# Four-layer graph network on one core: the first layer's preparation in sixteen staggered phases, with node halves in partition halves

### Which function is being tuned?

```python
x = layernorm(x + L0_gnn(x, H, adj, ...))      # layer 0; layers 1 to 3 follow and are unchanged

def _L0_gnn_ref(x, H, adj, nhid, W, W_ind, a_node, a_gn, a_ge, fcW, fcb, av):   # x: (8, 1024, 64), H: (1024, 64)
    h = x @ W
    maskEN = H.T
    s = jax.nn.leaky_relu(h @ a_node, 0.2)
    logits = jnp.where(maskEN[None, :, :] > 0, s[:, None, :], NEG)
    alpha = jax.nn.softmax(logits, axis=-1)
    agg = jnp.einsum('ben,bnf->bef', alpha, h)
    beta = jax.nn.sigmoid((h @ a_gn)[:, None, :] + (agg @ a_ge)[:, :, None])
    all_he = beta[..., None] * h[:, None, :, :] + (1.0 - beta[..., None]) * agg[:, :, None, :]
    deg = jnp.maximum(adj.sum(-1), 1.0)[:, None]
    industry = jnp.einsum('nm,bmf->bnf', adj / deg, x @ W_ind)
    all_he = jax.nn.elu(all_he)
    he = jax.nn.elu(agg)
    def attn_scores(f):
        return jnp.tanh(f @ fcW + fcb) @ av
    se = attn_scores(he)
    logits2 = jnp.where(H[None, :, :] > 0, se[:, None, :], NEG)
    coefs1 = jax.nn.softmax(logits2, axis=-1)
    g = jnp.einsum('bne,benf->bnf', coefs1, all_he)
    pair = jnp.stack([industry, g], axis=2)
    coefs2 = jax.nn.softmax(attn_scores(pair), axis=-1)
    return jnp.einsum('bnk,bnkf->bnf', coefs2, pair)
```

### What does the change do?

`l0_prepare` is unrolled into 16 phases; batch b is 5 phases behind batch b-1, and up to four batches (lanes) are in flight. Nodes 0 to 511 lie in partitions 0 to 63 and nodes 512 to 1023 in partitions 64 to 127, so tiles are [128, 512], and maxima and sums of the two halves are swapped and joined. Each projection is two products of 512 columns, one on each half of the array's rows. The projection of h by node tiles is gone: alpha is applied to x itself (`gather`) and W0 after it (`agg`). The low part of beta is computed on GpSimd, and both parts reach BS by DMA. The subtraction of the maximum and the scaling of the coefficients are on VectorE, as before. The weights, the masks and x (2 MB) are loaded at the end of `l0_industry`, ahead of its store of the adjacency; x stays in tile X, and x transposed in the tile gP, which `l0_edges` overwrites later. SEL and SUM are built by GpSimd at the start of `l0_prepare`. The diff, cut (new copies, waits and tiles of the same kind are left out):

```diff
@@ l0_prepare @@
-def l0_prepare(nc, w, X, st):
...
+def l0_prepare(nc, w, X, st, SEL, SUM):
...
+    PHASES, LAG, LANES = 16, 5, 4
+    Q = NT // 2
...
+        xP = st["xP"]
...
+        lg_ = lanes("lg", [P, HALF])
+        al_ = lanes("al", [P, HALF])
...
-        pro = {k: m.sem("l0_" + k) for k in ("avec", "L_ps", "masks", "avb")}
+        cT_ = lanes("cT", [P, HALF])
+        bt_ = lanes("bt", [P, HALF])
+        hi_ = lanes("bhi", [P, HALF], F16)
+        lo_ = lanes("blo", [P, HALF], F16)
+        psN_ = [m.ps(f"psNd{l}", [P, HALF]) for l in range(LANES)]
+        psG_ = [m.ps(f"psGt{i}", [P, HALF]) for i in range(2)]
+        psH = m.ps("psHt", [P, N])
...
+        def flow(steps):
+            for time in range(PHASES + LAG * (B - 1)):
+                for b in range(B):
+                    for step in steps.get(time - LAG * b, ()):
+                        step(b, b % LANES)
...
+                def move_hi(b, l):
+                    sp.wait_ge(S["beta_hi"], b + 1)
+                    for h in range(2):
+                        sp.dma_start(st["BS"][0:E, b, cols(h, HALF)], hi_[l][part(h), :]).then_inc(hi_moved[l], 16)
...
+                flow({12: (move_hi,), 13: (move_lo,), 15: (store_c,)})
...
+            @block.gpsimd
+            def _(pool):
+                pool.memset(SEL[:, :, :], 0.0).then_inc(pro["sel"], 1)
+                pool.memset(SUM[:, :], 0.0).then_inc(pro["sel"], 1)
+                pool.wait_ge(pro["sel"], 2)
+                for k in range(2):
+                    pool.affine_select(out=SEL[:, :, :], in_=SEL[:, :, :], compare_op=ALU.not_equal, fill=1.0 / SPLIT,
+                                       base=-E * k, pattern=[[-1, E], [0, D]], channel_multiplier=1).then_inc(pro["sel"], 1)
...
+                def beta_low(b, l):
+                    pool.wait_ge(S["beta_hi"], b + 1)
...
+                    pool.tensor_tensor(out=lo_[l][:, :], in0=bt_[l][:, :], in1=hi_[l][:, :], op=ALU.subtract)\
+                        .then_inc(S["beta_lo"], 1)
+
+                flow({13: (beta_low,)})
...
+                def mask_nodes(b, l):
...
                     dve.tensor_tensor_reduce(out=al_[l][:, :], in0=lg_[l][:, :], in1=hT_neg[:, :], scale=1.0,
...
+                                             scalar=LOWEST, op0=ALU.add, op1=ALU.max, accum_out=s[:, 0:1])\
                         .then_inc(S["masked"], 1)
...
+                    for h in range(2):
+                        dve.tensor_copy(s[part(h), 1:2], s[part(1 - h), 0:1]).then_inc(S["mswap"], 1)
+                    dve.wait_ge(S["mswap"], 2 * b + 2)
+                    dve.tensor_scalar(out=s[:, 2:3], in0=s[:, 0:1], scalar1=s[:, 1:2], scalar2=-1.0,
+                                      op0=ALU.max, op1=ALU.mult).then_inc(S["nmax"], 1)
...
+                    dve.tensor_copy(hi_[l][:, :], bt_[l][:, :]).then_inc(S["beta_hi"], 1)
...
+                def coef_sub(b, l):
+                    co = co_[l][:, :, :, :].rearrange("p t h e -> p (t h) e")
+                    dve.wait_ge(S["c_max"], b + 1)
+                    dve.tensor_tensor(out=co, in0=co, in1=cst_[l][:, 0, :].unsqueeze(2).broadcast_to([P, NT, E]),
+                                       op=ALU.subtract).then_inc(S["c_sub"], 1)
+
...
+                flow({1: (lrelu, mask_nodes), 4: (alpha,), 7: (copy_u,), 8: (copy_agg,), 9: (edge_elu,),
+                      11: (coef_logits, coef_sub), 12: (beta,), 14: (coef_sum, coef_scale)})
...
+                    act.activation(al_[l][:, :], al_[l][:, :], ACT.Exp, bias=s[:, 2:3], accum_out=s[:, 3:4])\
                         .then_inc(S["alpha_exp"], 1)
...
+                    for h in range(2):
+                        act.activation(s[part(h), 4:5], s[part(1 - h), 3:4], ACT.Copy).then_inc(S["sswap"], 1)
...
+                flow({1: (slope,), 3: (alpha,), 4: (copy_ht,), 6: (copy_alpha,), 9: (edge_exp,), 10: (edge_tanh, spread_agg),
+                      11: (beta,), 13: (coef_exp,), 15: (copy_coefs,)})
...
+                def nodes(b, l):
...
+                    for h in range(2):
+                        last = pe.matmul(psN_[l][part(h), :], Lnode[part(h), 0:E], xP[part(h), b, :], start=True, stop=True)
+                    last.then_inc(S["nodes_ps"], 1)
...
-                def project_h(b, l):
-                    pe.wait_ge(S["ht_copied"], b + 1)
-                    for t in range(NT):
-                        last = pe.matmul(psP_[l][:, cols(t)], xb_[l][:, cols(t)], W2[:, :], start=True, stop=True)
-                    last.then_inc(S["projected_c"], 1)
...
+                    if b:
+                        pe.wait_ge(S["ht"], b)
+                    for h in range(2):
+                        last = pe.matmul(psH[:, cols(h, HALF)], W2[part(h), :], xP[part(h), b, :], start=True, stop=True)
+                    last.then_inc(S["ht_ps"], 1)
...
                 def alpha(b, l):
...
+                    for t in range(Q):
+                        last = pe.transpose(psN_[l][:, cols(t)], al_[l][:, cols(t)], ident[:, :])
                     last.then_inc(S["alphaT_ps"], 1)
...
-                def agg(b, l):
+                def gather(b, l):
                     pe.wait_ge(S["alphaT"], b + 1)
                     for t in range(NT):
...
+                        last = pe.matmul(psN_[l][0:D, 0:E], X[:, t, b, :], alT_[l][:, t % Q, t // Q, :],
                                          start=(t == 0), stop=(t == NT - 1))
...
+                def agg(b, l):
+                    pe.wait_ge(S["u"], b + 1)
+                    pe.matmul(psN_[l][:, E:2 * E], W2[0:D, :], uT_[l][:, :], start=True, stop=True).then_inc(S["agg_ps"], 1)
...
+                def project_gate(b, l):
...
+                    for h in range(2):
+                        last = pe.matmul(psG_[b % 2][part(h), :], Lgate[part(h), 0:E], xP[part(h), b, :],
+                                         start=True, stop=True)
+                    last.then_inc(S["gate_ps"], 1)
...
                 def coefs(b, l):
...
+                    for t in range(Q):
+                        last = pe.transpose(psN_[l][:, cols(t)], co_[l][:, t, :, :].rearrange("p h e -> p (h e)"), ident[:, :])
                     last.then_inc(S["cT_ps"], 1)
...
+                flow({0: (nodes,), 2: (project_ht,), 5: (alpha,), 7: (gather,), 8: (agg, project_gate), 10: (edge,),
+                      11: (edge_score,), 15: (coefs,)})
...
@@ l0_industry @@
+                later = [(X[:, :, :, :], w["x"]), (st["WT2"][:, 0:D], w["W0T"]), (st["WT2"][:, D:P], w["W0T"]),
+                         (st["wvec"][:, 0:1], w["a_node"]), (st["wvec"][:, 1:2], w["a_gn"]), (st["wvec"][:, 2:3], w["a_ge"]),
+                         (st["fcb"][:, :], w["fcb"]), (st["av"][:, 0:1], w["av"])]
+                for h in range(2):
+                    rows = slice(D * h, D * h + D)
+                    later += [(st["W2"][rows, 0:D], w["W0"]), (st["W2"][rows, D:P], w["W0"]), (st["fcW"][rows, :], w["fcW"]),
+                              (st["hT_neg"][rows, :], w["HT"][:, cols(h, HALF)]),
+                              (st["h_neg"][:, :, h, :], w["H"][:, cols(h, NT // 2), :])]
+                for dst, src in later:
+                    sp.dma_start(dst, src).then_inc(later_loaded, 16)
+                sp.wait_ge(later_loaded, 16 * len(later))
                 sp.wait_ge(adj_cast, NT)
                 sp.dma_start(w["adjT16"].rearrange("p (t n) -> p t n", n=N), adjH[:, :, :]).then_inc(adj_stored, 16)
...
@@ l0_edges @@
-                pool.memset(SEL[:, :, :], 0.0).then_inc(sel, 1)
-                pool.memset(SUM[:, :], 0.0).then_inc(sel, 1)
-                pool.wait_ge(sel, 2)
-                for k in range(2):
-                    pool.affine_select(out=SEL[:, :, :], in_=SEL[:, :, :], compare_op=ALU.not_equal, fill=1.0 / SPLIT,
-                                       base=-E * k, pattern=[[-1, E], [0, D]], channel_multiplier=1).then_inc(sel, 1)
...
-                pe.wait_ge(sel, 6)
...
```

More of the change, by code:

```diff
@@ L235, in l0_prepare @@
         avb = m.sb("avb", [P, P])
[L237 to L244, removed]
-        small_ = lanes("small0", [P, 8])
-        agT_ = lanes("agT", [P, 2, E])
-        ex_ = lanes("ex", [P, E])
-        he_ = lanes("he", [P, E])
+        W2, WT2, wvec, hT_neg, h_neg = (st[k] for k in ("W2", "WT2", "wvec", "hT_neg", "h_neg"))
@@ L249, in l0_prepare, with lanes @@
+        xP = st["xP"]
+        def lanes(name, shape, dt=F32):
+            return [m.sb(f"{name}{l}", shape, dt) for l in range(LANES)]
+        lg_ = lanes("lg", [P, HALF])
+        al_ = lanes("al", [P, HALF])
+        small_ = lanes("small0", [P, 8])
+        alT_ = lanes("alT", [P, Q, 2, E])
+        uT_ = lanes("uT", [D, E])
+        agT_ = lanes("agT", [P, E])
+        ex_ = lanes("ex", [D, E])
+        he_ = lanes("he", [D, E])
         Tse_ = lanes("Tse", [P, E])
+        co_ = lanes("co", [P, Q, 2, E])
@@ L250, in l0_prepare @@
         cst_ = lanes("cst", [P, 2, NT])
[L251 to L269, removed]
@@ L274, in l0_prepare @@
```

(192 more changed lines are left out.)

151 lines of the change are left out of this document (52 added, 99 removed).

### What did one profiled run look like?

How to read it: one execution, slowest core, us unless ns; L and a number is a source line. 1 busy time by engine, 2 the same in 40 slices (tenths; PEclk the granted TensorE clock), 3 DMA queues, 4 the chain that set the end, 5 groups by cost and what they waited for, 6 DMA issues and landing times. The chain is left out here.

```text
span 3312.4 us, 57523 instructions
## 1 busy us (share of the span) xinstructions
PE 2728.8 (82%) x14804; PEld 1429.1 (43%) x14804; DVE 2513.7 (76%) x4260; ACT 2368.3 (71%) x2971; POOL 2008.5 (61%) x1068
## 2 busy tenths in 40 slices
PE   7884666666675899999999999999996885986995
PEld 5561111111143555555555555555553553544553
DVE  4356999999967788888888888888885997334666
ACT  1335888888845888888888888888884774223765
POOL 1005999999964777777777777777772001003655
PEclk9566999999986999999999999999997997995998
DMA  4104878877723999999999999999994000000000
GB/s 153 36 19 114 210 209 208 210 207 210 211 75 61 181 184 185 184 185 184 184 185 184 184 185 184 184 185 184 184 181 75 1 0 28 1 1 16 10 1 26
DMA packets 1142387, 431.33 MB, mean 130 GB/s; under 512 B 1104433, under 2 KB 1105585, under 8 KB 1141169
## 3 DMA queue, kind: packets, MB, share of 16 engines
q1 hardware_dynamic: 1142320, 430.50, 61.4%
HBM read 153.51 MB, written 6.29 MB: 48 GB/s over the span
## 5 line engine op out<-in xcount | busy, mean ns | idle before, releaser
L1322 POOL TENSOR_TENSOR Ln<-Z,Hn 128x1024 f16<-128x1024 f32 x512 | 1093.0, 2135 | 343.8 <-ACT Hn L1482 340.7
L1531 DVE CUSTOM_DVE_ANT_0 Z<-psS,neg 128x1024 f32<-128x1024 f32 x512 | 625.5, 1222 | 172.3 <-PE psS L1367 142.8
L1472 ACT ACTIVATE Z<-Z,nb,TS 128x1024 f32<-128x1024 f32 x512 | 630.5, 1232 | 123.0 <-DVE nb L1541 121.3
L802 POOL TENSOR_TENSOR X<-elu,cc 128x1024 f32<-128x1024 f32 x256 | 612.5, 2425 | 34.2 <-DVE elu L864 13.3
L1482 ACT ACTIVATE Hn<-Z 128x1024 f16<-128x1024 f32 x512 | 541.2, 1057 | 53.6 <-ACT Z L1472 40.8
L1367 PE MATMUL psS<-XT,GT 128*128 (+1 forms) x2048 | 529.2, 381 | 4.3 <-DVE mx L1531 1.6
L1383 PE MATMUL psAtt<-EH,XP 128*128 128x512 f16 x1024 | 390.8, 382 | 49.0 <-DMA EL<-Ln 46.3
L1384 PE MATMUL psAtt<-EL,XP 128*128 128x512 f16 x1024 | 390.1, 381 | 0.0
L885 ACT ACTIVATE elu<-v,aggP 128x1024 f32<-128x1024 f32 x256 | 294.3, 1149 | 90.2 <-DVE v L856 82.8
L819 PE MATMUL psB<-BS,SEL 128*128 (+1 forms) x512 | 162.5, 401 | 233.6 <-DVE v L856 215.2
L856 DVE SCALAR_TENSOR_TENSOR v<-hT,aggP,psB 128x1024 f32<-128x1024 f32 x256 | 325.7, 1272 | 25.6 <-PE psB L819 25.2
(11 more groups left out here) (322 smaller groups left out, 4694.3 us busy)
## 6 DMA issues: line engine op xcount, KB each, us to landing
cc<-coef_rows SPq DMA_DIRECT2D x512, 256.0 KB, 4.1
EH<-Hn SPq DMA_TRANSPOSE x512, 3.3
EL<-Ln SPq DMA_TRANSPOSE x512, 3.3
adjT<-in_adjT SPq DMA_DIRECT2D x4, 1024.0 KB, 15.4
adjn<-in_adj SPq DMA_DIRECT2D x8, 512.0 KB, 4.0
xTi<-in_xT SPq DMA_DIRECT2D x4, 512.0 KB, 8.0
adjT<-adjH SPq DMA_DIRECT2D x1, 2048.0 KB
xT_batch<-in_xT SPq DMA_DIRECT2D x8, 256.0 KB, 3.6
```

Of the source, the lines that this page charges most:

```text
L802: pool.tensor_tensor(out=y[:, k, :], in0=el[:, k, :], in1=cc[:, k, :], op=ALU.mult)\
L1322: pool.tensor_tensor(out=Ln[:, r, :], in0=Z[:, r, :], in1=Hn[:, r, :], op=ALU.subtract)\
L1472: act.activation(Z[:, r, :], Z[:, r, :], ACT.Exp, bias=nb[:, r:r + 1], scale=TS[q][:, 0:1], accum_out=rs[q][:, t:t + 1]).then_inc(S["exps" ...
L1531: dve.tensor_tensor_reduce(out=Z[:, r, :], in0=psS[t % 2][:, :], in1=neg[:, t, :], scale=1.0, scalar=LOWEST, op0=ALU.add, op1=ALU.max, acc ...
```

### How fast was the old version?

| | us |
|---|---|
| time, median of 3 (3311.74 to 3314.08) | 3312.1 |
| time of the profiled execution | 3314.36 |
| its span | 3312.4 |
| TensorE matmul busy in the span | 2728.8 |
| VectorE busy | 2513.7 |
| ScalarE busy | 2368.3 |
| GpSimd busy | 2008.5 |

### What was predicted before the run?

TensorE was taken to bound the preparation for most of its time. The terms 28 + 7 + 7 + 8 + 12.5 gave 62 us less, so 3250 us, expected between 3210 and 3282.

### Faster or slower?

Change in run time: -2.3%.

The changed kernel takes 3235.7 us (median of 4 runs, 3234.9 to 3237.9) against 3312.6 us, a ratio of 0.9768 (95% interval 0.9752 to 0.9785): 76.9 us less. The span of the profiled execution goes from 3312.4 to 3234.3 us.

What follows compares the result with a forecast made beforehand.

Steps and rivals of the forecast that it cites:

- Removing the projection of h by node tiles saves 28 us: Preparation, TensorE: the change removes the projection of h by node tiles, 28.1 us, counted as 28.
- The coefficients' transposes halve, 7 us: Preparation, TensorE: the coefficients' transposes are halved, saving about 7 of 14.1 us.
- The two halves may overlap, 7 us: Preparation's remaining projections: products on different row halves, if overlapping, lose up to half of each; 7 us counted.
- the case of full overlap: Preparation's projections: overlapped halves would instead bring the kernel to about 3220 us; no separate chance given.
- Four batches in flight shorten the tail, 8 us: Preparation's end: four batches in flight instead of two shorten the serial tail (256 to 276 us), estimated 8 us.
- The moved loads count 0: Industry stage: loads ahead of the 2 MB store delay it some 11 us, about what they took before; counted 0.
- Building the selection elsewhere saves 12.5 us: Edge stage's entrance: building the selection moves off it and runs beside the prologue, saving 12.5 us.
- The feared other side, 3325 us: Preparation: TensorE waits every step, clock stays low, some 20 us longer; store costs over 11; 3325 us; slower: 0.04.

Runs made afterwards that it cites:

- another variant of the old kernel: Kernel before, pair loop kept, with only the overlap of the two row halves in its four projections: 3290.6 us against 3310.7, ratio 0.994.

### Why was the prediction right in sum, and wrong in its parts?

The prediction was 3250 us, 62 us less; measured were 3235.7, 76.9 us less. Direction and range were right, several terms were not. "Stage" is the time from the preparation's first projection to the first product of the edge stage: 197.7 us before, 118.8 after. 12.5 of the 197.7 were the building of the selection matrices at the edge stage's entrance, so the preparation's body became 66.4 us shorter (185.2 to 118.8).

- **Main cause, measured.** TensorE sets the pace of the preparation, and the change left it less work and fewer gaps: its busy time there fell from 152.9 to 82.8 us. Two parts of the change were taken out, each by itself. With the two row halves of each projection made to run one after the other, the kernel took 35.3 us more (TensorE busy 59.4 of 60 us); up to 12 us of that is the added wait, and the granted clock in the stage fell from 0.64 to 0.50 with it. With two batches in flight instead of up to four, it took 18.9 us more, with 5.8 us of TensorE gaps in 16.5. The two strengthen each other: in the old pair loop the overlap alone, on four projections a batch, brought 20.2 us. No run took out both, so it is not shown that the two costs add up.
- **"Removing the projection of h by node tiles saves 28 us": wrong.** Its 28.1 us of TensorE time was taken at full size as time of the kernel. Put back into the changed kernel, its result unused and with a wait behind it, it made the kernel 8.1 us faster (stage 112.8 instead of 118.8 us). It took up idle time of TensorE, and the granted clock rose to 0.79 from 0.64 over the stage (0.99 from 0.62 between 120 and 160 us), so TensorE's busy time grew by only 3.6 us. The removal by itself brings nothing in the new schedule. Whether the work or the wait raised the clock was not separated, and what the removal would have brought alone in the old kernel was not run.
- **"The coefficients' transposes halve, 7 us": a little less, and not tested.** Their TensorE time went from 14.1 to 8.7 us. What that is worth in time of the kernel was not run.
- **A term that was missing.** The product that applies alpha went from 28.3 us of TensorE time to 13.7, as its stationary operand has 64 columns instead of 128; the added product with W0 took 4.9. The prediction had no price for these 9.7 us. No run takes this part out either.
- **"The two halves may overlap, 7 us": the mechanism was right, the size far too small.** In the middle batches 1024 columns of the node and gate projections took 1.97 us, where they took 3.5 before at a granted clock of 0.5. The three projections that stayed went from 64.8 to 39.3 us of TensorE time. The price of 7 us was a hedge between overlap and none; the case of full overlap, named apart at 3220 us, counted the 28 us of the removed projection as well. The Trainium skill, "TensorE: Matmul & The Clock Gate", section "Part 3: Packing small matmuls — row/col tiling", says that products on different row groups of the array run at the same time. The trace agrees: 1.97 us for a pair of 512 columns, 3.98 with a wait between them.
- **"Four batches in flight shorten the tail, 8 us": right for the tail, but the loop was left out.** From the last score product to the edge stage's entrance it went from 20.3 to 11.5 us, 8.8 less. The stagger also fills the gaps inside the loop, which had no price: with two batches in flight a batch took 16.5 us instead of 13.5, and the stage 24.2 us more.
- **"The moved loads count 0": wrong, 11.5 us.** The loads moved into the industry stage, which runs ahead of the preparation. The prediction took that stage to end behind its store of the adjacency. In the old kernel it did not: the store's transfers were over by 74 us, and the last result was written at 77.3. In the new kernel its own projection took 1.98 us a batch instead of 3.67, and everything behind it came 9.3 us earlier, the last result at 68.0. So the store, behind 13.3 us of loads, was issued at 69.66 instead of 65.66 us, 4 us later and not 11, and the industry stage ended behind it at about 77.0 us instead of 78.4. The 10.1 us for which VectorE had waited for the loads were gone. The prediction had not looked at this second use of the row halves. Without the 9.3 us, an estimate from these figures, only some 2 of the 11.5 us would be left.
- **"Building the selection elsewhere saves 12.5 us": gone from the entrance, but mostly paid elsewhere.** Beside GpSimd's building, VectorE's first masking took 3.85 instead of 0.69 us and the mask scaling 3.20 instead of 0.42. With the building put back at the entrance, the kernel took 3237.5 us, 1.7 more with overlapping runs, and the stretch up to the edge stage was 5.5 us longer. So the move is worth 5.5 us at most.
- **The feared other side, 3325 us, did not come.** TensorE does wait at a crossing of engines, 2.5 us a batch, but the granted clock of the middle batches stayed at 0.62, as before.
- **What was given back.** The stages up to the heads of layer 1 gained 88.0 us, the heads lost 9.7 (1455.0 to 1464.7 us), although their code is unchanged. The loss is spread over them, and the DMA engines are 96 to 99% busy there, with their transposing transfers. With 42 more small loads in the old kernel the heads took 1460.6 us, and 1451.8 in another variant of the old kernel in the same job. These are single executions; they point to something ahead of the heads that reaches them, and what it is stays open.

The forecast fell inside its range partly by luck: terms that brought little or nothing (the removed projection's 28 us, most of the entrance's 12.5) and terms that were too small or missing (overlap, loop, alpha's product, industry stage) offset each other.

### What carries over to other kernels?

Where a float32 product contracts over 64 rows only, put the two halves of the moving data into the two partition halves and issue the products next to each other: 1024 columns went from 3.5 to 1.97 us. Such work saved on an engine shows fully only if the schedule keeps that engine fed: the overlap of four projections a batch brought 20 us in a pair loop, that of three 23 to 35 us in a staggered one, with what the clock lost without it. Before counting removed TensorE work as time, ask what its granted clock will be without it.

### What did the runs show of the hardware that was not expected?

- More TensorE work gave a shorter stage: with the useless products in the gap, and a wait behind them, the granted clock from 120 to 160 us was 0.99 and the stage 112.8 us, without them about 0.62 and 118.8 us.
- A busy TensorE is no sign of the full clock: with the halves one after the other it was busy 59.4 of 60 us at a granted 0.50.
- Some of VectorE's instructions take five to eight times as long beside GpSimd on a tile of 128x4096: beside an affine_select 3.85 instead of 0.69 us (masking) and 3.20 instead of 0.42 us (scaling of a mask in SBUF), beside a memset 3.35 instead of 0.47 us (two small scalings). Each ended 0.1 to 0.5 us after the GpSimd instruction. Others kept their length beside an affine_select: the copy of 128x128 out of PSUM took 0.29 us with and without it. The Trainium skill, "GPSIMD Engine Reference", section "1. Specifications", says that GpSimd shares its SBUF interfaces with VectorE and that VectorE instructions with two SBUF inputs are among those that contend. The trace agrees: the masking, with two SBUF inputs, is among the slowed ones.
